# Gathers given out singly, and side steps one pair later, in a three-stage kernel

**Trace summary.** The page is one execution under the profiler, slowest core; times in us unless marked ns, Lnnn a source line. Parts: engine busy times, 40 slices in busy tenths (PEclk is TensorE's granted clock), DMA queues, the critical chain, the costliest instruction groups (busy, mean ns, idle before and its releaser), DMA issues.

```text
span 445.4 us, 11683 instructions
## 1 busy us (share of the span) xinstructions
PE 394.9 (89%) x3605; PEld 278.7 (63%) x3606; DVE 349.0 (78%) x1302; ACT 286.6 (64%) x589; POOL 247.1 (55%) x348
## 2 busy tenths in 40 slices
PE   7989999999898857889888889976899899999974
PEld 7735487877676744556564656554577677878733
DVE  5887578888959886878897898976588978888865
ACT  1396687755676754787677778765765467677630
POOL 8685554436461136374747566476635848565440
PEclk9996999999999965999999999999999899999999
DMA  7920114554443411000000001011221221221127
GB/s 232 314 104 14 35 49 142 172 183 152 131 138 118 169 37 35 21 8 20 25 13 25 27 20 31 25 32 31 61 56 43 67 61 53 54 58 47 38 83 231
DMA packets 25861, 35.15 MB, mean 79 GB/s; under 512 B 4282, under 2 KB 18546, under 8 KB 24659
## 3 DMA queue, kind: packets, MB, share of 16 engines
q1 hardware_dynamic: 20866, 24.62, 16.9%
q0 software_dynamic: 4944, 9.90, 7.9%
HBM read 15.45 MB, written 18.24 MB: 76 GB/s over the span
## 4 chain that ended last, share of the span: by engine, by line
PE 59%; DVE 21%; issue 6%; ACT 6%; POOL 3%; DMA 3%; DVEq 1%; SPq 1%; POOLq 0%; ACTq 0%
PE bank L973 13%; PE bank L992 12%; PE bank L982 6%; DVE mx L2135 5%; PE bank L1182 3%; PE bank L2496 2%; DMA early<-y_scratch 2%; PE bank L1901 2%; PE bank L1919 2%; PE bank L962 2%; PE bank L1177 2%; ACT early L1713 2%; PE bank L2002 1%; PE bank L1853 1%; PE bank L1923 1%
## 5 line engine op out<-in xcount | busy, mean ns | idle before, releaser
L992 PEld LDWEIGHTS bank<-w2c,hT 128*128 128x128 f32 x624 | 76.6, 194 | 23.5 <-issue 22.6
L992 PE MATMUL bank<-w2c,hT 128*128 x624 | 78.1, 279 | 4.6 <-ACT hT L761 4.6
L973 PE MATMUL bank<-w1s,xT 128*128 x156 | 74.2, 597 | 1.1 <-DVE w2c L2370 0.6
L2135 DVE TENSOR_REDUCE mx<-bank 128x4 f32<-128x1024 f32 (+1 forms) x48 | 58.5, 1221 | 13.8 <-PE bank L1862 13.3
L1713 ACT ACTIVATE early<-bank 128x768 f32<-128x768 f32 x64 | 51.8, 812 | 23.7 <-PE bank L1909 23.1
L1378 DVE BATCH_NORM_STATS2 st<-wide 128x6 f32<-128x512 f32 x78 | 50.1, 683 | 20.1 <-ACT wide L755 19.9
L761 ACT COPY hT<-bank 128x1024 f32<-128x1024 f32 (+1 forms) x40 | 39.5, 988 | 33.2 <-PE bank L982 33.2
L514 POOL DMA_INDIRECT xgw<-xn_scratch,slot_u x39 | 37.3, 957 | 35.5 <-PE bank L962 24.3
L483 POOL DMA_INDIRECT y_scratch<-yo,dest_u x39 | 38.9, 996 | 30.8 <-PE bank L982 11.9
L580 POOL DMA_INDIRECT yk<-y_scratch,posi x32 | 32.2, 1007 | 42.4 <-DMA y_scratch<-yo 17.6
L755 ACT ACTIVATE wide<-bank 128x1024 f32<-128x1024 f32 (+1 forms) x40 | 40.1, 1001 | 11.8 <-PE bank L973 11.1
(11 more groups left out here) (380 smaller groups left out, 894.2 us busy)
## 6 DMA issues: line engine op xcount, KB each, us to landing
xr_scratch<-row_buf SPq DMA_DIRECT2D x8, 1032.0 KB
xgw<-xr_scratch SPq DMA_DIRECT2D x39, 64.5 KB, 1.8
y_scratch<-yo SPq DMA_DIRECT2D x19, 128.0 KB, 1.8
w1s<-in_L_ffn_W_dram SPq DMA_DIRECT2D x1, 2048.0 KB, 10.9
early<-y_scratch SPq DMA_DIRECT2D x8, 256.0 KB, 3.6
xn_scratch<-row_buf SPq DMA_DIRECT2D x1, 1024.0 KB
out_dram<-xs SPq DMA_DIRECT2D x8, 128.0 KB, 2.5
row_buf<-row_buf SPq DMA_DIRECT2D x6, 128.0 KB
```

Of the source, the lines that this page charges most:

```text
L973: last = pe.matmul(bank[h_at[u] + j][:], xT[:, u, j, :], w1s[:, bass.ds(e * FF, FF)], start=True, stop=True)
L992: last = pe.matmul(o[:, j * DIM:(j + 1) * DIM], hT[:, u, j, c * P:(c + 1) * P], w2c[:, bass.ds(e * (FC * DIM) + c * DIM, DIM)], start=(c = ...
L2135: dve.tensor_reduce(mx[:, c:c + 2 * per].rearrange("p (a q) -> p q a", q=2), quad[:, low:low + 2, :].rearrange("p q (a e) -> p q a e", a=p ...
```

**Timings so far.**

| | before |
|---|---|
| time, median of 3 | 449.43 us |
| the profiled execution | 447.5 us, span 445.4 us |
| busy TensorE | 394.9 us (89%) |
| busy VectorE | 349.0 us (78%) |
| busy ScalarE | 286.6 us (64%) |
| busy GpSimd | 247.1 us (55%) |
| chain that ended last | TensorE 59%, VectorE 21%, issue 6%, ScalarE 6%, GpSimd 3%, DMA 3% |
| mean granted TensorE clock | 0.965 of full speed |

**Reference program.**

```python
x = x + 0.5 * _L0_ffn_ref(_layernorm(x), Wr, br, W1, b1, g1, be1, W2, b2, g2, be2)
x = x + _L0_attn_ref(_layernorm(x), Wq, Wk, Wv, Wo, lq1, lk1, lq2, lk2)
x = x + 0.5 * _L0_ffn_ref(_layernorm(x), Wr, br, W1, b1, g1, be1, W2, b2, g2, be2)

# _L0_ffn_ref
logits = xt @ Wr + br
probs, idx = jax.lax.top_k(softmax(logits), 2)
h = layernorm(relu(einsum('td,edf->etf', xt, W1) + b1)) * g1 + be1
y = layernorm(relu(einsum('etf,efd->etd', h, W2) + b2)) * g2 + be2
out = einsum('te,etd->td', gate, y)

# _L0_attn_ref: 8 heads, two score maps each, causal
w = attn[:, :, 0] - lam * attn[:, :, 1]
o = w @ v;  o = o * rsqrt(mean(o * o) + EPS) * (1.0 - LAMBDA_INIT)
return o.reshape(B, S, 128) @ Wo.T
```

**Modification.** Four things are changed. In the loop's last ten pairs GpSimd gives the fetches of rows out one at a time, each behind a step of TensorE (the turn of the input, the first product, the second product), and batch 0's and 1's results are fetched one token tile per pair. The side steps of batch 0 on TensorE, ScalarE and VectorE stand one pair later, and the norm and its turn for batch 1 in the last pair (ScalarE's list, cut below, moves in the same way). In attention, the fetches for batches 2 and 3 are given out behind single score steps, with the four of batch 3 behind the root of batch 2, and three of batch 4's behind one later step each. SyncE empties the rows of the second sort behind pairs 1 to 9, instead of behind every second pair from 1 to 17 (1 MB each).

```diff
--- before.py
+++ after.py
@@ -376,8 +376,8 @@
                     sp.wait_ge(S["yf"], p + 1)
                     sp.dma_start(y_dram[2 * p * P:(2 * p + k) * P, :].rearrange("(j p) d -> p j d", p=P), yo[:, p % 2, 0:k, :]
                                  ).then_inc(S[f"yst{p % 2}"], 16)
-                    if p % 2 == 1 and p // 2 <= NE:
-                        empty_rows(sp, sems["f2"], p // 2)
+                    if 1 <= p <= NE + 1:
+                        empty_rows(sp, sems["f2"], p - 1)
                 return
             for d in range(BATCH - 2):
                 second_copies(sp, S, d)
@@ -534,22 +534,36 @@
                 for j in tiles[p + 4]:
                     gather(2 * p + 8 + j, 2 * (p % 2) + j)
 
+            def gather_apart(p):
+
+                for j in tiles[p + 4]:
+                    pool.wait_ge(S[("xTp", "h")[j]], p + 3 - j)
+                    gather(2 * p + 8 + j, 2 * (p % 2) + j)
+                pool.wait_ge(S["A"], p + 1)
+
             for p in range(BESIDE + 2):
                 gather_pair(p)
             pool.wait_ge(S["gsum"], 1)
             pool.wait_ge(S["yst0"], 8 * BESIDE)
             pool.wait_ge(S["yst1"], 8 * BESIDE)
-            gather_rows(pool, 0, (0,))
-            gather_pair(BESIDE + 2)
-            gather_rows(pool, 0, (1,))
-            gather_pair(BESIDE + 3)
+            token_rows(pool, 0, 0, 0)
+            gather_apart(BESIDE + 2)
+            token_rows(pool, 0, 1, 0)
+            gather_apart(BESIDE + 3)
+            pool.wait_ge(S["yld0"], ROWS // 2)
+            token_rows(pool, 0, 0, 1)
+            gather_apart(BESIDE + 4)
+            token_rows(pool, 0, 1, 1)
+            gather_apart(BESIDE + 5)
             root(pool, 0)
-            gather_pair(BESIDE + 4)
-            gather_rows(pool, 1, (0,))
-            gather_pair(BESIDE + 5)
-            gather_rows(pool, 1, (1,))
-            gather_pair(BESIDE + 6)
-            gather_pair(BESIDE + 7)
+            token_rows(pool, 1, 2, 0)
+            gather_apart(BESIDE + 6)
+            token_rows(pool, 1, 3, 0)
+            gather_apart(BESIDE + 7)
+            pool.wait_ge(S["yld1"], ROWS // 2)
+            token_rows(pool, 1, 2, 1)
+            pool.wait_ge(S["A"], BESIDE + 9)
+            token_rows(pool, 1, 3, 1)
             root(pool, 1)
             pool.tensor_scalar(picks[:, 0, 0, :], lo_iota[:, 0:NE], float(TT), None, ALU.mult).then_inc(F["base"], 1)
             bias_rows(pool)
...
@@ -1073,33 +1087,33 @@
                     pe.wait_ge(s_ld_a, 80)
                     pe.wait_ge(S["be2a"], 4)
                     turn_weights(pe, BESIDE_BANK)
-                if m == 6:
+                if m == 7:
                     project(pe, 0, 0, BESIDE_BANK)
-                if m == 9:
+                if m == 10:
                     pe.wait_ge(A["kTc"], 1)
                     turn8(pe, q6, 0, BESIDE_BANK).then_inc(A["qTp"], 1)
-                if m == 10:
+                if m == 11:
                     pe.wait_ge(A["kTc"], 2)
                     turn8(pe, q6, 1, BESIDE_BANK).then_inc(A["qTp"], 1)
+
+            def behind(m):
+
+                if m == 6:
+                    pe.wait_ge(A["wTc"], 1)
+                    turn_norm(pe, 0, BESIDE_BANK)
+                if m == 7:
+                    pe.wait_ge(A["vc"], 1)
+                    project(pe, 0, 1, BESIDE_BANK)
+                if m == 9:
+                    pe.wait_ge(A["kcopy"], 1)
+                    pe.wait_ge(A["vc"], 2)
+                    turn8(pe, k6, 0, BESIDE_BANK).then_inc(A["kTp"], 1)
+                if m == 10:
+                    pe.wait_ge(A["qTc"], 1)
+                    turn8(pe, k6, 1, BESIDE_BANK).then_inc(A["kTp"], 1)
                 if m == 11:
                     pe.wait_ge(A["qTc"], 2)
                     turn_norm(pe, 1, BESIDE_BANK)
-
-            def behind(m):
-
-                if m == 5:
-                    pe.wait_ge(A["wTc"], 1)
-                    turn_norm(pe, 0, BESIDE_BANK)
-                if m == 6:
-                    pe.wait_ge(A["vc"], 1)
-                    project(pe, 0, 1, BESIDE_BANK)
-                if m == 8:
-                    pe.wait_ge(A["kcopy"], 1)
-                    pe.wait_ge(A["vc"], 2)
-                    turn8(pe, k6, 0, BESIDE_BANK).then_inc(A["kTp"], 1)
-                if m == 9:
-                    pe.wait_ge(A["qTc"], 1)
-                    turn8(pe, k6, 1, BESIDE_BANK).then_inc(A["kTp"], 1)
 
             def shared_bias(q):
                 if first and q:
@@ -1453,16 +1467,13 @@
 
                 if m < 4:
                     add_bias(m)
-                if m == 4:
-                    steps["early_combine"](0, 1)
-                    steps["statistics"](0)
-                if m == 5:
+                if m == 6:
                     steps["norm"](0)
-                if m == 7:
+                if m == 8:
                     steps["split"](0, 0)
-                if m == 8:
+                if m == 9:
                     steps["pieces"](0)
-                if m == 10:
+                if m == 11:
                     steps["norm"](1)
 
             def behind(m):
@@ -1470,10 +1481,13 @@
                 if m == 3:
                     dve.wait_ge(S["be2a"], 4)
                     steps["early_combine"](0, 0)
-                if m == 7:
+                if m == 5:
+                    steps["early_combine"](0, 1)
+                    steps["statistics"](0)
+                if m == 8:
                     steps["split"](0, 1)
                     steps["early_combine"](1, 0)
-                if m == 8:
+                if m == 10:
                     steps["early_combine"](1, 1)
                     steps["statistics"](1)
 
@@ -1625,12 +1639,26 @@
 
             pool.wait_ge(S["yst0"], 8 * PAIRS)
             pool.wait_ge(S["yst1"], 8 * PAIRS)
-            gather_rows(pool, 2, (0, 1))
+            pool.wait_ge(S["yld0"], landed(0))
+            token_rows(pool, 2, 4, 0)
+            pool.wait_ge(A["s"], 3)
+            token_rows(pool, 2, 5, 0)
+            pool.wait_ge(A["s"], 4)
+            token_rows(pool, 2, 4, 1)
+            pool.wait_ge(A["s"], 5)
+            token_rows(pool, 2, 5, 1)
             pool.wait_ge(S["xnst"], EMPTIED)
             row_numbers(pool, 1).then_inc(F["base"], 1)
-            gather_rows(pool, 3, (0,))
             root(pool, 2)
-            gather_rows(pool, 3, (1,))
+            pool.wait_ge(S["yld1"], landed(3) - ROWS)
+            token_rows(pool, 3, 6, 0)
+            behind_scores(2, 1)
+            token_rows(pool, 3, 7, 0)
+            behind_scores(2, 2)
+            pool.wait_ge(S["yld1"], landed(3) - ROWS // 2)
+            token_rows(pool, 3, 6, 1)
+            behind_scores(2, 3)
+            token_rows(pool, 3, 7, 1)
             for t in range(2, BATCH + 3):
                 A_, B_, C_, D_ = stages_of(t)
                 if A_ and t > 2:
@@ -1642,7 +1670,7 @@
                     scatter(pool, F, 8)
                 if 4 <= t <= BATCH + 1:
                     batch_norm(t - 4)
-                if 2 <= t < BATCH - 2:
+                if 3 <= t < BATCH - 2:
                     behind_scores(t, 0)
                     rows_apart(t, 0, 0)
                 for g, r, k in SCATTERED[0].get(t, ()):
@@ -1658,9 +1686,12 @@
                     pool.wait_ge(A["msq"], t - 2)
                     pool.tensor_tensor(orr[:], oms[:], neg_half[:, 0:2 * HEADS], ALU.pow).then_inc(A["rms"], 1)
                 if 2 <= t < BATCH - 2:
-                    behind_scores(t, 4)
+                    if t == 2:
+                        behind_scores(t, 4)
+                        rows_apart(t, 0, 0)
+                    behind_scores(t, 5 if t == 2 else 4)
                     rows_apart(t, 0, 1)
-                    behind_scores(t, 5)
+                    behind_scores(t, 6 if t == 2 else 5)
                     rows_apart(t, 1, 0)
                     behind_scores(t, 7)
                     rows_apart(t, 1, 1)
```

More of the change, by code:

```diff
@@ L842, in between @@
             def between(m):
-                if m == 6:
+                if m == 7:
                     projected(act, 0, 0, BESIDE_BANK)
-                if m == 7:
+                if m == 8:
                     piece(act, 0, 0)
-                if m == 9:
+                if m == 10:
                     turned_half(act, qT_of(0), BESIDE_BANK, "q", 0, 0)
-                if m == 10:
+                if m == 11:
                     turned_half(act, qT_of(0), BESIDE_BANK, "q", 0, 1)
-                if m == 11:
-                    turned_norm(act, 1, BESIDE_BANK)
             def behind(m):
@@ L858, in behind @@
                     turned_weights(act, BESIDE_BANK)
-                if m == 5:
+                if m == 6:
                     turned_norm(act, 0, BESIDE_BANK)
-                if m == 6:
+                if m == 7:
                     projected(act, 0, 1, BESIDE_BANK)
                     filled_values(act, 0)
-                if m == 7:
+                if m == 8:
```

(6 more changed lines are left out.)

**Outcome.** New time over old: 1.0105, so slower.

The kernel after takes 452.59 us (median of 10 runs, 450.91 to 455.11), the kernel before 448.31 us beside it (10 runs, 445.5 to 449.89): a ratio of 1.0105 with a 95% interval of 1.0075 to 1.0134, so about 4.7 us slower by the ratio and 4.3 us by the medians. The profiled execution took 452.93 us with a span of 450.8 us, 5.4 us above that of before.

A forecast was written before the change was run, and what follows sets the result against it. It took TensorE to bound the loop's last twelve pairs, a plain pair taking about 4.6 us. Terms -1.05 - 0.6 + 0.4 + 0.6 = -0.65 us gave 448.8 us, between 447.2 and 450.5 us.

The forecast's parts named there:

- price of 0.6 us for this part: Attention: batch 3's root comes about 2.4 us later; about 0.6 us of the delay reaches the path.
- The gain of 1.05 us from the reading of expert numbers: Loop, m = 5: the waiting turn no longer stands ahead of reading the next three pairs' expert numbers, saving about 1.05 us.
- The gain of 0.6 us from less crowding on VectorE: Loop, m = 7 and 8: batch 1's sums and statistics leave the pieces alone, saving about half of 1.30 us, estimated 0.6 us.
- The loss of 0.4 us at the loop's end: Last pair: batch 1's norm and turn stand directly ahead of the first scores, an estimated 0.4 us lost.
- The single fetches in the loop: GpSimd's fetches given out singly in the loop: claimed to lie off the path; no size given.
- The rival that was named: Delayed root holds VectorE the full 1.5 us, crowding moves with the steps, only the issue is saved: 450.3 us; slower had 0.27.

**Why the prediction was wrong.**

It forecast 448.8 us, slightly faster, from four terms: gains of 1.05 and 0.6 us in the loop, a loss of 0.4 us at the loop's end, and a loss of 0.6 us in attention. The kernel after takes 452.59 us against 448.31 us.

**The main cause** is the later list of GpSimd in attention. With that part of the change alone the kernel took 453.15 us against 447.92 us, 0.97% more (0.65 to 1.29%), which covers the measured 1.05%; the loop's part alone (single fetches, side steps one pair later) and SyncE's part alone (rows emptied behind pairs 1 to 9) changed nothing (0.9993 and 0.9999 of before). The step of the prediction that failed is its price of 0.6 us for this part. The prediction saw that batch 3's four fetches now follow batch 2's root and later score steps, that batch 4's fetches are pushed behind them, and that GpSimd's root for batch 3 (the power that batch 3's norm on VectorE waits for) comes about 2.4 us later. It came 2.3 us later (191.75 instead of 189.49 us), and what that cost in its own turn was near the forecast, 0.7 us in the kernel after and 0.3 us with attention's part alone. Two other costs were put at nothing.

**The first cost left out** stands just ahead of the root. GpSimd's combining of batch 3's rows also came 5 us later, and there it ran beside two VectorE instructions that take queries and keys apart. They took 0.73 and 1.09 us, where they had taken 0.41 and 0.42 us. VectorE and what waits for it lost 1.2 us in the kernel after and about 0.7 us with attention's part alone. With the root, the direct loss was 1.9 us and 1.0 us.

That a delay of this size in this turn is enough for the whole loss was shown by delaying only this root, by an extra GpSimd instruction of 2.9 us, with every fetch in its old place. That cost 1.2 us in its own turn, and the kernel became slower by 1.35% (0.72 to 1.97%).

**The second cost left out** is what such a shift does to TensorE's clock in the turns behind it. In the profiled execution of before the clock is at 2.4 GHz from 180 to 340 us. After the change it falls to 1.2 GHz for about 3.4 us at 219 us and again at 301 us, and the kernel stands 1.4 and 1.6 us later behind these two places. The Trainium skill's page "TensorE: Matmul & The Clock Gate", section "What's actually happening", says that the array's clock is throttled by default and that activity releases it, with 1.2 and 2.4 GHz as its two states; the trace agrees on the two states, with granted clocks of 0.50 and 1.00. With TensorE's waits filled with products that nothing reads, the clock stayed up through these turns and attention's part cost 1.6 us over a control with the same filling, instead of 5.2 us. That is what supports the clock's share. The runs without a trace point the same way: the mean granted clock was 0.963 over 25 runs of the kernel before and 0.958 over 10 with attention's part alone. That is an estimated 5 us more at 1.2 GHz, which at half the clock is at most 2.4 us of the 4.3 us between their mean spans.

The clock's share is not fully settled. The intervals of the filled pair overlap, and only one execution of each kernel has a trace. TensorE's waits ahead of 219 us were the same before, where the clock stayed up, so what made it fall is not shown. And the kernels with SyncE's part alone and with the loop's part alone had such stretches in their traces too (three from 216 to 302 us, and one at 298 us), with unchanged medians; the first of these traces had led that of before by 2.7 us when its three stretches began.

**The gain of 1.05 us from the reading of expert numbers**, which followed the turn of batch 0's norm, came only in part. The issue behind the turn is gone, but the turn itself now waits 0.94 us instead of 0.36 us, so the idle time there fell by 0.5 us. **The gain of 0.6 us from less crowding on VectorE** did not come: the two waits, 0.72 and 0.58 us, became 1.32 and 0.53 us. The prediction read them in pairs 7 and 8 and had batch 1's sums and statistics move two pairs. In the trace both waits stand at pair 8, and only the second sum and the statistics moved two pairs; the first sum moved one, together with the splitting that it crowded. **The loss of 0.4 us at the loop's end** was too small: TensorE waited 1.87 us for the norm of batch 1 in the last pair, and the first scores came 1.0 us later than before. Together these three terms were to gain 1.25 us; with the loop's part alone the time was 0.9993 of before (0.9962 to 1.0025, or 1.7 us less to 1.1 us more), so no gain is shown.

**The single fetches in the loop** were said to lie off the path; with the loop's part alone no loss showed in the time. Emptying rows behind every pair doubled the DMA rate (308 instead of 151 GB/s around 85 us) and cost nothing: with that alone the time was 0.9999 of before.

**The rival that was named**, in which the late root holds VectorE for 1.5 us and the crowding moves along, had the right instruction and was right on the crowding. VectorE waited 0.79 us for the root and not 1.5 us, and the rival's 450.3 us fell short because it, too, left out the combining beside VectorE and the clock behind it.

**What to carry to other kernels.**

An engine that works through one list delays its smallest instruction by everything that stands ahead of it: here a root of 0.7 us, behind four fetches and a wait for a landing. When transfers are moved to later places, follow the list to the next instruction that another engine waits for, and give that one the earlier place (no run here tried this). Look also at what VectorE does beside the arithmetic that moves: here its instructions took up to 2.6 times as long (1.09 instead of 0.42 us). And where TensorE waits for part of every turn, price a delay not by its own length alone but look at the granted clock in the turns behind it.

**What was not expected of the hardware.**

A delay of about 1 us in one turn of attention's pipeline went with 5.2 and 5.7 us in the medians (453.15 against 447.92 us, 453.69 against 447.99 us). Where the clock is low matters, and not only how long: from 40 us to the end of the span the traces of before and after have 26.6 and 28.9 us at 1.2 GHz, 2.3 us apart, with spans 5.4 us apart. Before has most of it behind the loop, from 158 to 178 us.

The length of a VectorE instruction depended on what GpSimd did beside it. Before, the instructions that take queries and keys apart took 0.41 to 0.43 us in all 12 executions from 178 to 290 us, with GpSimd idle or giving out a fetch. Beside GpSimd's combining the same instructions took 0.73 and 1.09 us after the change, and 0.90 us with attention's part alone.

A fetch's row in the timeline ends long before its data are there: the fetch at 186.28 us is busy for 0.94 us, and the chain has its landing 2.54 us behind its start. The Trainium skill's page "Perfetto Trace Analysis", section "Summary: the profiler window per engine type", says that for transfers issued by GpSimd the profile hides the actual movement of the data; this trace agrees.
